# B's first four rows copied from one SBUF partition each to all 128 by DMA, both softplus calls in one stay, four exponentials in a row

## The chip, the cores and the metric

One Trainium2 chip, 8 cores. Each core takes two of the sixteen sequences and runs the same program, with the weights repeated; the cores don't exchange anything. The metric is the device time of the slowest core, in microseconds, as the median of several executions. All data are float32.

## What is computed

For x of 16 sequences of 256 tokens by 128 features:

```
xn  = layernorm(x)
out = x + mamba(xn) + ffn(xn)

mamba:  x_in, z = split(xn @ in_proj.T)          # 256 channels each
        x_in  = silu(causal_conv4(x_in) + conv_b)
        delta_in, B, C = split(x_in @ x_proj.T)   # 256, 16, 16
        delta = softplus(delta_in @ dt_proj.T + dt_b)
        h[t]  = exp(delta[t] * A) * h[t-1] + delta[t] * x_in[t] * B[t]     # 16 states per channel
        y[t]  = sum over states of h[t] * C[t] + D * x_in[t]
        return (y * silu(z)) @ out_proj.T
ffn:    fp4(x) quantises blocks of 16 to 4-bit values and back
        return fp4(silu(fp4(xn) @ fp4(w_gate).T) * (fp4(xn) @ fp4(w_up).T)) @ fp4(w_down).T
```

## The kernel before, in words

A core holds 512 tokens (two sequences). The 256 channels are two halves of 128, one channel to a partition, with the 512 tokens along the free axis. The 16 states of a half are handled one at a time, so there are 32 recurrences; they are grouped in 8 steps `n` of 4 states `j` (steps 0 to 3 are half 0, steps 4 to 7 half 1).

One recurrence is: ScalarE (ACT) writes `exp(dt * A)` to a PSUM bank (`expo`, L327); `dbx = u * B` with `u = dt * x_in` is made, where B is one row of 512 tokens that every partition needs; VectorE (DVE) runs a scan over 512 tokens (`scan`, L550). TensorE (PE) then transposes the state by blocks (L708), ACT copies it out of PSUM (`move_turned`, L334), and PE contracts it with a diagonal layout of C (`sum_states`, L733). Step 7 is not turned: DVE multiplies its states with rows of C (`times_c`, L566) and PE adds them in `join_y`.

The rows of B and C come from one product, `bc_rows` (32 rows of 512, one row on each of partitions 0 to 31), which ACT copies from PSUM (L383). Two ways lead from there to all partitions. For states 0 to 3 of step 0 PE multiplies `bc_rows` by a column of the identity broadcast to 128 columns (`b_over_partitions`, L822) and DVE multiplies `u` with the PSUM bank (`first_dbx`, L539). For all others SyncE (SP) stores `bc_rows` to DRAM (L286), waits for it, and reads each row 128 times into `b_rows` (`spread`, L281, two DMAs of 512 KB for four states); GpSimd (POOL) then makes `dbx` two states at a time (`times_b`, L678). SP's queue holds, in this order: store of `bc_rows`; B of states 4 to 7; four small scatters of C into a zeroed DRAM tensor; B of states 8 to 11; the first half of `c_diag`; B of states 12 to 15; the second half of `c_diag`; B of states 0 to 3 (for step 4); and later C's last four rows.

The order on each engine is written out by hand, and semaphores join the engines. The feed-forward part is threaded into the same queues: weight and activation quantisation before step 0, gate and up products with their silus in step 0, the quantisation of the hidden layer in steps 1 to 6. Among its pieces are POOL's `by_rcp` (L225, after step 3's `dbx`) and `by_scale` (L232, after step 5's), and DVE's `small_scale` (L221), `exponent` (L226), `step_up` (L229) and `step_off` (L230). In step 0 ACT's order is: softplus of half 0 (L380), a table load, the copy of `bc_rows`, two exps, the copies of gateT and upT, two exps, a table load, softplus of half 1 (L388), the copies of downT and xqT, a table load, silus (L407, L410), a table load.

Of the kernel before, what the change touches and what calls it, by code (L numbers as in the profile page):

```python
# [50 lines left out]
def mamba_ffn_program(nc, x, in_proj_w, conv_w, conv_b, x_proj_w, dt_proj_w, dt_proj_b, A_log, D,  # L51
# [11 lines left out]
    with ExitStack() as ctx:  # L63
# [247 lines left out]
        def _(act):  # L311
# [73 lines left out]
            def softplus_1():  # L385
                act.preload_act_table_set("softplus")
                act.wait_ge(made["delta"], 2)
                act.activation(dt[:, 1, :], misc_ps[0][:, :], ACT.Softplus, bias=dtb_col[:, 1:2]).then_inc(dt_done, 1)  # L388

            def move_gate_up(m):  # L390
                act.wait_ge(turned_ffn, m + 1)
                act.copy((gateT, upT)[m][:, :], turn_ps[1 - m][:, 0:HID]).then_inc(moved_ffn, 1)

            def move_down_xq():
                act.wait_ge(turned_ffn, 3)
# [2 lines left out]
                last.then_inc(moved_ffn, 1)
                act.wait_ge(made["xqT"], 1)
                act.copy(xqT[:, :], y_ps[0][:, :]).then_inc(moved["xqT"], 1)  # L400

            def silus():

                act.preload_act_table_set("silu_and_others")
                for i, e in enumerate((1, 0)):
                    act.wait_ge(made["z"], i + 1)
# [17 lines left out]
            for n in range(STEPS):  # L424
                expo(n, 0)
                expo(n, 1)
                if n == 0:
                    move_gate_up(0)
                    move_gate_up(1)
                else:  # L430
# [522 lines left out]
```

## Time and profile before

| | us |
|---|---|
| median of 3 runs (range) | 94.27 (93.72 to 94.54) |
| the profiled execution, its time | 94.59 |
| its span (slowest core, core 5) | 92.8 |
| time outside the span (94.59 - 92.8) | 1.8 |
| spans of the eight cores | 89.9 to 92.8 |
| busy: PE, DVE, ACT, POOL | 71.0, 75.9, 60.1, 52.7 |

All times in the rows are microseconds from the start of the span of core 5. In a timeline a row gives start, length, engine, line, operation, output<-inputs, count, and in brackets the engine's idle time before it with its releaser. "SPq" rows are DMA issues, not transfers. A row of the windows view gives the stretch, its length, the busy time and count of PE, PEld (weight loads), DVE, ACT and POOL, the granted TensorE clock, the DMA share and GB/s; "DMA share" is the mean busy share of the 16 DMA engines and GB/s is what they moved together.

### The profile page before, as it was taken

Reading aid. Unit: us, or ns where it says so; the run is one execution under the profiler, and the core shown is the slowest. Engines: PE = TensorE matmul, PEld = TensorE weight load, DVE = VectorE, ACT = ScalarE, POOL = GpSimd, SP = SyncE. Lnnn points to the kernel's source line nnn. Section 1 sums busy time; section 2 is a strip of 40 time slices with the busy share of each in tenths; the row PEclk is TensorE's granted clock in tenths of the full one; section 3 lists DMA queues with packets and bytes.
Section 4 is the critical chain, followed back from the end, with each engine's and each line's share of the span. In section 5 each row is a group of like instructions: output and inputs, shape, how many; then the busy total and the mean of one; then the engine's idle time right before and its main releaser. Section 6 shows DMA issues by size and latency. Waiting matters only on the chain.

```text
span 92.8 us, 1501 instructions; the slowest of 8 cores (89.9 to 92.8 us)
## 1 busy us (share of the span) xinstructions
PE 71.0 (77%) x569; PEld 48.4 (52%) x569; DVE 75.9 (82%) x99; ACT 60.1 (65%) x105; POOL 52.7 (57%) x33
## 2 busy tenths in 40 slices
PE   3922999979698998985496089299996897998370
PEld 2202476422235544673484068187794796995370
DVE  0005799999998770699999999999999989999960
ACT  5000875978905999997734858868988999772000
POOL 6600006241960799922980779999579999930000
PEclk9999589999999999999957957957999999999999
DMA  0789770000039589878940000039000000000003
GB/s 13 190 207 251 251 307 0 0 0 0 14 101 263 184 309 184 184 177 337 404 161 0 0 7 0 0 72 358 28 0 0 0 0 0 7 0 0 0 0 113
DMA packets 6258, 9.56 MB, mean 103 GB/s; under 512 B 1510, under 2 KB 4556, under 8 KB 6124
## 3 DMA queue, kind: packets, MB, share of 16 engines
q1 hardware_dynamic: 5980, 9.22, 33.1%
q10 hardware_dynamic: 272, 0.26, 1.1%
q8 instruction: 4, 0.07, 0.3%
q14 instruction: 2, 0.02, 0.1%
HBM read 8.07 MB, written 1.41 MB: 102 GB/s over the span
## 4 chain that ended last, share of the span: by engine, by line
POOL 37%; DVE 20%; issue 15%; DMA 14%; ACT 4%; PE 4%; POOLq 3%; DVEq 0%
POOL dbx L678 31%; DMA x_sb<-in_L_attn_x 8%; DMA b_rows<-bc_rows_dram 5%; DVE dbx L566 4%; DVE hs L550 4%; POOL fp_quotients L232 3%; POOL fp_quotients L225 3%; POOLq L63 3%; PE y_ps L795 2%; DVE conv_x L505 2%; DMA bc_rows_dram<-bc_rows 2%; PE misc_ps L868 2%; DVE qx_scale L221 2%; DVE ffn_scale L224 1%; ACT L381 1%
## 5 line engine op out<-in xcount | busy, mean ns | idle before, releaser
L678 POOL TENSOR_TENSOR dbx<-u,b_rows 128x1024 f32<-128x1024 f32 x14 | 34.9, 2531 | 6.9 <-DMA b_rows<-bc_rows_dram 6.3
L550 DVE TENSOR_TENSOR_SCAN hs<-dA_ps,dbx 128x512 f32<-128x512 f32 x32 | 37.0, 1202 | 0.5 <-ACT dA_ps L327 0.3
L708 PE MATMUL turn_ps<-ident,hs 128*128 128x128 f32 x112 | 18.5, 316 | 9.5 <-DVE hs L550 8.9
L327 ACT ACTIVATE dA_ps<-dt,A_col 128x510 f32<-128x510 f32 x32 | 21.8, 695 | 6.0 <-DVE hs L550 5.9
L708 PEld LDWEIGHTS turn_ps<-ident,hs 128*128 128x128 f32 x112 | 15.6, 200 | 12.5 <-DVE hs L550 10.5
L334 ACT COPY hT<-turn_ps 128x512 f32<-128x512 f32 x28 | 15.2, 591 | 2.6 <-PE turn_ps L708 2.4
L733 PE MATMUL y_ps<-hT,c_diag 128*32 128x128 f32 x224 | 9.6, 329 | 0.0
L733 PEld LDWEIGHTS y_ps<-hT,c_diag 128*32 128x32 f32 x224 | 7.6, 152 | 1.4 <-issue 0.5
L225 POOL TENSOR_TENSOR fp_quotients<-fp_values,ffn_scale 128x1120 f32<-128x1120 f32 x1 | 2.1, 2097 | 10.9 <-DVE ffn_scale L223 10.9
L460 DVE BATCH_NORM_STATS2 stats<-x_sb 128x6 f32<-128x128 f32 x4 | 0.9, 280 | 8.0 <-DMA x_sb<-in_L_attn_x 8.0
L232 POOL TENSOR_TENSOR fp_quotients<-fp_quotients,ffn_scale 128x384 f32<-128x384 f32 (+1 forms) x3 | 2.8, 949 | 4.2 <-DVE fp_quotients L230 4.2
L339 ACT ACTIVATE rstd<-meanvar 128x4 f32<-128x4 f32 x1 | 0.2, 205 | 7.3 <-DVE meanvar L463 7.3
L751 PE MATMUL misc_ps<-ident 128*128 128x512 f32 x4 | 3.8, 1101 | 1.5 <-POOL ident L644 1.5
L557 DVE TENSOR_TENSOR fp_values<-fp_values,misc_ps 128x352 f32<-128x352 f32 x3 | 1.6, 520 | 3.6 <-PE misc_ps L745 3.4
L225 POOL TENSOR_TENSOR fp_quotients<-fp_values,qh_scale 128x1408 f32<-128x1408 f32 x1 | 2.6, 2587 | 3.2 <-DVE qh_scale L223 3.2
L566 DVE TENSOR_TENSOR dbx<-hs,b_rows 128x512 f32<-128x512 f32 x4 | 4.1, 1061 | 0.0
L230 DVE SCALAR_TENSOR_TENSOR fp_quotients<-fp_steps,fp_quotients 128x384 f32<-128x384 f32 (+2 forms) x3 | 4.0, 1333 | 0.0
L739 PE MATMUL turn_ps<-ident,dtw_nat 128*128 128x128 f32 x4 | 0.9, 378 | 3.5 <-DMA xp_nat<-in_L_attn_x_proj_w 3.5
L745 PE MATMUL misc_ps<-xnT,convT 128*128 128x512 f32 x8 | 3.6, 592 | 0.0
L232 POOL TENSOR_TENSOR fp_quotients<-fp_quotients,qh_scale 128x1408 f32<-128x1408 f32 x1 | 2.6, 2600 | 1.6 <-DVE fp_quotients L230 1.6
L739 PEld LDWEIGHTS turn_ps<-ident,dtw_nat 128*128 128x128 f32 x4 | 0.5, 166 | 5.1 <-DMA xp_nat<-in_L_attn_x_proj_w 5.1
L863 PE MATMUL misc_ps<-downT,hqT 128*128 128x128 f32 (+1 forms) x24 | 3.0, 274 | 0.0
(143 smaller groups left out, 128.5 us busy)
## 6 DMA issues: line engine op xcount, KB each, us to landing
b_rows<-bc_rows_dram SPq DMA_DIRECT2D x10, 512.0 KB, 5.8
c_diag_dram<-c_diag SPq DMA_DIRECT2D x1, 1024.0 KB, 4.3
c_diag<-c_diag_dram SPq DMA_DIRECT2D x2, 512.0 KB, 9.5
x_sb<-in_L_attn_x SPq DMA_DIRECT2D x1, 256.0 KB, 7.3
dtw_nat<-in_L_attn_dt_proj_w ACTq DMA_DIRECT2D x1, 256.0 KB, 5.2
xp_nat<-in_L_attn_x_proj_w SPq DMA_DIRECT2D x1, 256.0 KB, 7.5
in_nat<-in_L_attn_in_proj_w SPq DMA_DIRECT2D x1, 256.0 KB, 5.6
out<-x_sb SPq DMA_DIRECT2D x2, 128.0 KB, 1.9
```

The source lines that it names most:

```text
L225: by_rcp = lambda eng, sc, src, q: eng.tensor_tensor(blk(q), blk(src), wide(sc, 2), ALU.mult)
L230: step_off = lambda eng, q, stp: eng.scalar_tensor_tensor(out=q, in0=stp, scalar=ROUND, in1=q, op0=ALU.max, op1=ALU.subtract)
L232: by_scale = lambda eng, sc, q: eng.tensor_tensor(blk(q), blk(q), wide(sc, 1), ALU.mult)
L327: act.activation(cols(dA_ps[j % 2][:, :]), cols(dt[:, half, :]), ACT.Exp, scale=A_col[:, half, s:s + 1]).then_inc(exp_done, 1)
L334: act.copy(hT[:, n % 2, 4 * q:4 * q + 4, :].rearrange("p o d -> p (o d)"), turn_ps[q % 2][:, :]).then_inc(hT_moved, 1)
L550: dve.tensor_tensor_scan(out=hs[n % 3][:, TOK * j:TOK * j + TOK], data0=dA_ps[j % 2][:, :], data1=dbx[n % 3][:, j, :], initial=0.0, op0=AL ...
L566: dve.tensor_tensor(prod[:, j, :], hs[(STEPS - 1) % 3][:, TOK * j:TOK * j + TOK], c_rows[:, j, :], ALU.mult).then_inc(multiplied, 1)
L678: pool.tensor_tensor(dbx[n % 3][:, 2 * p:2 * p + 2, :], u[:, half, :].unsqueeze(1).broadcast_to([P, 2, TOK]), b_rows[:, SG * sg + 2 * p:SG ...
L708: last = pe.transpose(turn_ps[q % 2][:, o * P:o * P + P], cols[:, 4 * q + o, :], ident[:, :])
L733: last = pe.matmul(y, lhsT=by_off(c_diag[:, sg, :])[:, off, :], rhs=hT[:, n % 2, off, :], start=False, stop=(n in (NSG - 1, STEPS - 2) and ...
L745: last = pe.matmul(ps, lhsT=l, rhs=r, start=(k == 0), stop=(k == len(lhs) - 1))
L751: pe.matmul(misc_ps[0][:, :], lhsT=ident[:, :], rhs=ident[:, :].unsqueeze(1).broadcast_to([P, TILES, P]), start=True, stop=True)
```

## The change

- On PE the product for `bc_rows` comes first, ahead of both products for delta, and on ACT its copy comes ahead of the softplus; both softplus calls follow back to back, with one table load before and one after.
- States 0 to 3 of B no longer go through PE. SP issues four DMAs of 256 KB (`b_rows[:, s, :] <- bc_rows[s]`), each reading one 2 KB row of one partition 128 times and writing it to all 128 partitions. They stand ahead of the store of `bc_rows` to DRAM in SP's queue. The late spread of states 0 to 3 is dropped.
- DVE's `first_dbx` covers states 0 and 1 from `b_rows`; POOL makes states 2 and 3, as the first item of its `times_b` sequence, and also `u` of half 1 and the sum of prod 0 and 1.
- The four exps of step 0 run in a row, into four PSUM banks (the two `dA_ps` and the two `y_ps`).
- The copies of gateT, upT and xqT go to DVE; downT is turned and copied in steps 1 and 2. The last transposes of y write the order that the gate wants, so that `gate_0` reads plainly. The block maxima of the hidden layer go to PSUM and `small_scale` reads them there.

On SP, after the loads: the names are tensors, `x4` a count of equal rows. Before:

```order
L277 DMA c_diag_dram<-c_diag 128x2048
L286 DMA bc_rows_dram<-bc_rows 32x512
L281 DMA b_rows<-bc_rows_dram 128x1024 x2
L292 DMA c_diag_dram<-bc_rows 4x32x16 x4
L281 DMA b_rows<-bc_rows_dram 128x1024 x2
L297 DMA c_diag<-c_diag_dram 128x1024
L281 DMA b_rows<-bc_rows_dram 128x1024 x2
L299 DMA c_diag<-c_diag_dram 128x1024
L281 DMA b_rows<-bc_rows_dram 128x1024 x4
```

After:

```order
L282 DMA c_diag_dram<-c_diag 128x2048
L293 DMA b_rows<-bc_rows 128x1x512 x4
L295 DMA bc_rows_dram<-bc_rows 32x512
L286 DMA b_rows<-bc_rows_dram 128x1024 x2
L301 DMA c_diag_dram<-bc_rows 4x32x16 x4
L286 DMA b_rows<-bc_rows_dram 128x1024 x2
L306 DMA c_diag<-c_diag_dram 128x1024
L286 DMA b_rows<-bc_rows_dram 128x1024 x2
L308 DMA c_diag<-c_diag_dram 128x1024
L286 DMA b_rows<-bc_rows_dram 128x1024 x2
```

Four transfers out of `bc_rows` itself now stand ahead of the store to DRAM and of all else, and two spreads at the end are gone.

On POOL, from the last weight scaling on. Before:

```order
L232 TENSOR_TENSOR fp_quotients<-fp_quotients,ffn_scale 128x352
L678 TENSOR_TENSOR dbx<-u,b_rows 128x1024 x6
L225 TENSOR_TENSOR fp_quotients<-fp_values,qh_scale 128x1408
L678 TENSOR_TENSOR dbx<-u,b_rows 128x1024 x4
L232 TENSOR_TENSOR fp_quotients<-fp_quotients,qh_scale 128x1408
```

After:

```order
L234 TENSOR_TENSOR fp_quotients<-fp_quotients,ffn_scale 128x352
L678 TENSOR_TENSOR dbx<-u,b_rows 128x1024 x3
L685 TENSOR_TENSOR u<-dt,x_in 128x512
L678 TENSOR_TENSOR dbx<-u,b_rows 128x1024 x4
L227 TENSOR_TENSOR fp_quotients<-fp_values,qh_scale 128x1408
L678 TENSOR_TENSOR dbx<-u,b_rows 128x1024 x4
L234 TENSOR_TENSOR fp_quotients<-fp_quotients,qh_scale 128x1408
```

One pair of `dbx` (states 2 and 3 of step 0) and `u` of half 1 are added ahead of the scaling of the hidden layer.

On DVE, around step 0 (u is `dt * x_in`, hs the scans, fp_values the hidden layer). Before:

```order
L531 TENSOR_TENSOR u<-dt,x_in 128x512 [waits x_done,dt_done]
L230 SCALAR_TENSOR_TENSOR fp_quotients<-fp_steps,fp_quotients 128x736
L539 TENSOR_TENSOR dbx<-u,y_ps 128x512 [waits b_made,u_done0]
L539 TENSOR_TENSOR dbx<-u,misc_ps 128x512 [waits b_made]
L550 SCALAR_TENSOR_TENSOR hs<-dA_ps,dbx 128x512 [waits dbx_first,exp_done] x2
L539 TENSOR_TENSOR dbx<-u,turn_ps 128x512 [waits b_made] x2
L550 SCALAR_TENSOR_TENSOR hs<-dA_ps,dbx 128x512 [waits dbx_first,exp_done] x2
```

After:

```order
L530 TENSOR_TENSOR u<-dt,x_in 128x512 [waits x_done,dt_done]
L532 COPY gateT<-turn_ps 128x352 [waits turned_ffn]
L534 COPY xqT<-turn_ps 128x512 [waits made_xqT]
L536 COPY upT<-misc_ps 128x352 [waits turned_ffn]
L543 TENSOR_TENSOR dbx<-u,b_rows 128x512 [waits b_loaded0_0,u_done0]
L543 TENSOR_TENSOR dbx<-u,b_rows 128x512
L554 SCALAR_TENSOR_TENSOR hs<-dA_ps,dbx 128x512 [waits dbx_first,exp_done] x2
L554 SCALAR_TENSOR_TENSOR hs<-y_ps,dbx 128x512 [waits dbx_done,exp_done]
L554 SCALAR_TENSOR_TENSOR hs<-y_ps,dbx 128x512 [waits exp_done]
```

Where the first two scans waited for PE's broadcast (`b_made`), they now wait for DMA (`b_loaded0_0`), and the next two wait for POOL (`dbx_done`), which waits for DMA in its turn.

The diff, cut to what the prediction speaks of:

```diff
@@ SP
             sp.wait_ge(moved["bc"], 1)
+            for s in range(SG):
+                one_row = bc_rows[s:s + 1, :]
+                sp.dma_start(b_rows[:, s, :], bass.AP(one_row.tensor, one_row.offset, [list(one_row.ap[0]), [0, P], [1, TOK]])
+                             ).then_inc(b_loaded[0][s // 2], 16)
             sp.dma_start(bc_dram, bc_rows[:, :]).then_inc(bc_stored, 16)
...
-            spread(b_rows[:, 0:SG, :], 0, b_loaded[0])
-            sp.wait_ge(dbx_done, PAIRS * NSG)
+            sp.wait_ge(dbx_done, PAIRS * NSG + 1)
@@ ACT
+            act.wait_ge(made["bc"], 1)
+            act.copy(bc_rows[:, :], y_ps[0][0:2 * STATES, :]).then_inc(moved["bc"], 1)
             act.wait_ge(made["delta"], 1)
             act.activation(dt[:, 0, :], y_ps[1][:, :], ACT.Softplus, bias=dtb_col[:, 0:1]).then_inc(dt_done, 1)
+            act.wait_ge(made["delta"], 2)
+            act.activation(dt[:, 1, :], misc_ps[0][:, :], ACT.Softplus, bias=dtb_col[:, 1:2]).then_inc(dt_done, 1)
             act.preload_act_table_set("natural_log_exp_and_others")
-            act.wait_ge(made["bc"], 1)
-            act.copy(bc_rows[:, :], y_ps[0][0:2 * STATES, :]).then_inc(moved["bc"], 1)
...
@@ DVE first_dbx, scan, hidden scale
-                dve.wait_ge(b_made, j + 1)
-                dve.tensor_tensor(dbx[0][:, j, :], u[:, 0, :], b_bank(j)[:, :], ALU.mult).then_inc(dbx_first, 1)
+                    dve.wait_ge(b_loaded[0][0], 32)
+                dve.tensor_tensor(dbx[0][:, j, :], u[:, 0, :], b_rows[:, j, :], ALU.mult).then_inc(dbx_first, 1)
...
-                if n == 0:
+                if m < 2:
                     dve.wait_ge(dbx_first, j + 1)
                 elif j % 2 == 0:
-                    dve.wait_ge(dbx_done, PAIRS * (n - 1) + j // 2 + 1)
+                    dve.wait_ge(dbx_done, PAIRS * n + j // 2)
...
-                        dve.wait_ge(multiplied, 2)
-                        dve.tensor_tensor(prod[:, 0, :], prod[:, 0, :], prod[:, 1, :], ALU.add).then_inc(multiplied, 1)
...
-                        dve.tensor_tensor(u[:, 1, :], dt[:, 1, :], x_in[:, 1, :], ALU.mult).then_inc(u_done[1], 1)
...
-                    small_scale(dve, qh_scale).then_inc(qh_v, 1)
+                    dve.tensor_scalar(qh_scale[:, 1, :], qh_max, 1.0 / 6.0, 1e-12, ALU.mult, ALU.max).then_inc(qh_v, 1)
@@ POOL
-                for p in range(PAIRS):
+                for p in range(1 if n == 0 else 0, PAIRS):
                     if n <= NSG:
-                        pool.wait_ge(b_loaded[sg][p], 16)
+                        pool.wait_ge(b_loaded[sg][p], 16 if sg else 32)
...
-            for n in range(1, STEPS):
+            for n in range(STEPS):
                 times_b(n)
+                if n == 1:
+                    pool.wait_ge(dt_done, 2)
+                    pool.tensor_tensor(u[:, 1, :], dt[:, 1, :], x_in[:, 1, :], ALU.mult).then_inc(u_done[1], 1)
@@ PE
-            def b_over_partitions(s):
-                if s >= 2:
-                    pe.wait_ge(moved_ffn, s - 1)
-                pe.matmul(b_bank(s)[:, :], lhsT=ident[0:2 * STATES, s:s + 1].broadcast_to([2 * STATES, P]), rhs=bc_rows[:, :],
-                          start=True, stop=True).then_inc(b_made, 1)
```

## Rows read from the trace of the kernel before

**Rows 1.** The chain that ended last, in order of time: start, us, what.
```profile
24.56 1.64 DMA bc_rows_dram<-bc_rows
26.19 0.02 issue
26.21 4.34 DMA b_rows<-bc_rows_dram
...
30.68 5.60 POOL dbx L678 x3
36.29 1.34 issue
37.62 2.39 POOL dbx L678
40.01 3.56 issue
```

**Rows 2.** Timeline of ACT, then of PE, around the copy of bc_rows.
```profile
20.41 1.28 ACT L377 ACT_TABLE_LOAD   x1
21.96 0.69 ACT L380 ACTIVATE dt<-y_ps,small_T 128x512 f32<-128x512 f32 x1 [0.26 <-PE y_ps L795]
...
23.96 0.57 ACT L383 COPY bc_rows<-y_ps 32x512 f32<-32x512 f32 x1
24.44 1.29 ACT L327 ACTIVATE dA_ps<-dt,A_col 128x510 f32<-128x510 f32 x2
...
19.96 1.96 PE L795 MATMUL y_ps<-x_in,deltaT 128*128 128x512 f32 x4 [0.53 <-ACT x_in L373]
21.85 1.90 PE L745 MATMUL y_ps<-x_in,small_T 128*32 128x512 f32 x4
```

**Rows 3.** Windows: zero store from 128 partitions, store of bc_rows from 32, last spread.
```profile
11.00:13.00 2.00, 2.00 (x8) 1.63 (x9) 1.97 (x5) 1.64 (x6) 0.00 (x0) 0.64 1.00 414
25.40:25.60 0.20, 0.20 (x2) 0.05 (x1) 0.20 (x1) 0.20 (x1) 0.12 (x1) 1.00 0.96 246
64.00:64.50 0.50, 0.50 (x6) 0.50 (x6) 0.50 (x1) 0.50 (x1) 0.50 (x1) 1.00 1.00 410
```

**Rows 4.** Timeline of POOL in steps 1 to 5.
```profile
30.68 9.33 POOL L678 TENSOR_TENSOR dbx<-u,b_rows 128x1024 f32<-128x1024 f32 x4 [2.72 <-DMA b_rows<-bc_rows_dram]
43.61 4.69 POOL L678 TENSOR_TENSOR dbx<-u,b_rows 128x1024 f32<-128x1024 f32 x2 [3.59 <-DMA b_rows<-bc_rows_dram]
51.52 2.59 POOL L225 TENSOR_TENSOR fp_quotients<-fp_values,qh_scale 128x1408 f32<-128x1408 f32 x1 [3.22 <-DVE qh_scale L223]
```

**Rows 5.** Timeline of DVE, the rows on which the prediction draws.
```profile
37.72 0.52 DVE L557 TENSOR_TENSOR fp_values<-fp_values,misc_ps 128x352 f32<-128x352 f32 x1 [3.45 <-PE misc_ps L745]
...
39.93 2.33 DVE L550 TENSOR_TENSOR_SCAN hs<-dA_ps,dbx 128x512 f32<-128x512 f32 x2
...
53.60 1.05 DVE L608 TENSOR_TENSOR u<-dt,x_in 128x512 f32<-128x512 f32 x1
...
56.83 1.04 DVE L226 TENSOR_SCALAR fp_steps<-fp_quotients 128x1408 int32<-128x1408 int32 x1
...
83.28 0.69 DVE L598 TENSOR_TENSOR dbx<-dbx 128x512 f32<-128x512 f32 x1
83.89 2.33 DVE L550 TENSOR_TENSOR_SCAN hs<-dA_ps,dbx 128x512 f32<-128x512 f32 x2
```

**Rows 6.** ACT in step 0: from the second softplus to the next exp.
```profile
32.13 0.69 ACT L388 ACTIVATE dt<-misc_ps,small_T 128x512 f32<-128x512 f32 x1
...
35.09 1.08 ACT L407 ACTIVATE silu_z<-misc_ps 128x512 f32<-128x512 f32 x2
36.06 0.47 ACT L410 ACTIVATE fp_values<-y_ps 128x352 f32<-128x352 f32 x1
...
38.92 1.30 ACT L327 ACTIVATE dA_ps<-dt,A_col 128x510 f32<-128x510 f32 x2
```

**Rows 7.** The instructions of L221: duration ns min/median/max, first and last start.
```profile
L221 DVE TENSOR_SCALAR ffn_scale<-ffn_scale x1: 198/198/198, 13.5 to 13.5; 128x70 f32<-128x70 f32 x1
L221 DVE TENSOR_SCALAR qh_scale<-qh_scale x1: 2268/2268/2268, 46.1 to 46.1; 128x88 f32<-128x88 f32 x1
```

More of the change, by code:

```diff
@@ L377, in _, with move_down @@
             act.preload_act_table_set("softplus")
+            act.wait_ge(made["bc"], 1)
+            act.copy(bc_rows[:, :], y_ps[0][0:2 * STATES, :]).then_inc(moved["bc"], 1)
             act.wait_ge(made["delta"], 1)
             act.activation(dt[:, 0, :], y_ps[1][:, :], ACT.Softplus, bias=dtb_col[:, 0:1]).then_inc(dt_done, 1)
+            act.wait_ge(made["delta"], 2)
+            act.activation(dt[:, 1, :], misc_ps[0][:, :], ACT.Softplus, bias=dtb_col[:, 1:2]).then_inc(dt_done, 1)
             act.preload_act_table_set("natural_log_exp_and_others")
[L382 to L395 removed]
+            def move_down():
+                act.wait_ge(turned_down, 1)
                 for c, (_, n) in enumerate(HCHUNKS):
                     last = act.copy(downT[0:n, c, :], y_ps[1][0:n, c * P:c * P + P])
[L398 to L400 removed]
+                last.then_inc(moved_down, 1)
             def silus():
                 act.preload_act_table_set("silu_and_others")
[L405 to L406 removed]
+                for e in range(HALVES):
+                    act.wait_ge(made["z"], e + 1)
                     act.activation(silu_z[:, e, :], misc_ps[e][:, :], ACT.Silu).then_inc(moved["z"], 1)
@@ L426, in _ @@
                 expo(n, 1)
[L427 to L430 removed]
+                if n > 0:
                     move_turned(n - 1, 0)
@@ L520, in _ @@
             step_off(dve, *X_[2:]).then_inc(qx_v, 1)
+            step_off(dve, *W_up_down).then_inc(qw_v, 1)
             dve.wait_ge(moved_small, 1)
             dve.wait_ge(moved_deltaT, 1)
-            for q in range(2):
-                last = dve.memset(seqs(dA_ps[q][:, :])[:, :, 0:1], 0.0)
-            last.then_inc(dA_zeroed, 1)
+            dve.wait_ge(moved["bc"], 1)
+            for bank_in in (*dA_ps, y_ps[0]):
+                dve.memset(seqs(bank_in[:, :])[:, :, 0:1], 0.0)
+            dve.wait_ge(dt_done, 1)
+            dve.memset(seqs(y_ps[1][:, :])[:, :, 0:1], 0.0).then_inc(dA_zeroed, 1)
             dve.wait_ge(dt_done, 1)
@@ L531, in _ @@
             dve.tensor_tensor(u[:, 0, :], dt[:, 0, :], x_in[:, 0, :], ALU.mult).then_inc(u_done[0], 1)
-            step_off(dve, *W_up_down).then_inc(qw_v, 1)
+            dve.wait_ge(turned_ffn, 1)
+            dve.tensor_copy(gateT[:, :], gu_bank(0)[:, 0:HID]).then_inc(moved_gu, 1)
+            dve.wait_ge(made["xqT"], 1)
+            dve.tensor_copy(xqT[:, :], turn_ps[0][:, :]).then_inc(moved["xqT"], 1)
+            dve.wait_ge(turned_ffn, 2)
+            dve.tensor_copy(upT[:, :], gu_bank(1)[:, 0:HID]).then_inc(moved_gu, 1)
             def first_dbx(j):
@@ L704, in turn_states @@
                 else:
-                    pe.wait_ge(moved["gate"], 3 - i)
+                    pe.wait_ge(hid_done, 2 - i)
                 cols = hs[n % 3][:, :].rearrange("p (m o) -> p o m", o=OFFS)
@@ L715, in start_y @@
             def start_y(half):
-                if half == 0:
-                    pe.wait_ge(moved["xqT"], 1)
-                else:
-                    pe.wait_ge(hid_done, 2)
+                if half == 1:
+                    pe.wait_ge(moved_down, 1)
                 pe.wait_ge(D_ready, 1)
```

115 lines of the change are left out of this document (54 added, 61 removed).

## The prediction

> **What bounds the kernel now.** I read the chain that ended last first. Between 24.56 and 43.6 it is a chain of data movement: the store of `bc_rows` (1.64), the first spread of B (4.34), three of POOL's products and a part of a fourth at a time, and idle pieces of 1.34 and 3.56 before B's next parts are there [rows 1]. POOL's timeline says the same: it idles 2.72 us before step 1's products and 3.59 us before step 3's, both times for `b_rows` [rows 4]. So all of B sits behind one event, the landing of the store at 26.19, and behind a queue of DMAs in fixed order. After step 3 (43.61) POOL and DVE feed each other: POOL's `by_rcp` at 51.52 waited for DVE, and DVE's `exponent` at 56.83 needs its result [rows 4, 5]. From there DVE has work without a pause worth naming until near the end at 92.8. A microsecond lost by the DMA queue is therefore taken up by slack (the 3.2 us before `by_rcp`, and 2.7 us between its end at 54.11 and the `exponent`) only until this slack is used; beyond it everything slides.
>
> **The change, part by part.**
>
> *When `bc_rows` is ready.* Its product takes the place of delta's first one on PE: start 19.96, 1.96 long [rows 2], so it ends at 21.9. ACT's table load ends at 21.69, so the copy runs from 21.95 and takes its 0.57 as before [rows 2]: `bc_rows` stands at 22.5 instead of 24.5. Two microseconds gained, the best part of the change.
>
> *The four row DMAs, the term that decides.* Each reads one 2 KB row from one partition 128 times: 256 KB, four times, 1,048,576 bytes in all, on SP's queue ahead of all else. How long does that take? No row of before has a transfer out of a single partition, so I bound it from both sides. Lower end: the read of one place costs nothing extra. The last spread of C reads rows of DRAM 128 times over and goes at 410 GB/s with the DMA engines fully busy [rows 3]; then it is 2.6 us. Upper end: one partition gives all 16 engines together no more than one engine alone gets. The zero store out of `c_diag` reads 128 partitions at 414 GB/s at a share of 1.00, so an engine moves 414/16 = 25.9 GB/s [rows 3]; at this rate for all of them together the four rows take 1,048,576/25,900 = 40.5 us. Between the two, the nearest row is the only large read of this very tensor: the store of `bc_rows` to DRAM, out of 32 partitions. At a share of 0.96 it moved only 246 GB/s, so an engine got 246/(0.96 x 16) = 16.0 GB/s, against 25.9 out of 128 partitions and 25.6 into 128 of them [rows 3]. The engines were as busy and moved 0.62 as much: they waited at the source. Fewer source partitions than engines can serve, then, means sharing, and here sixteen engines share one. I take the upper end, 40.5 us.
>
> The Trainium skill (SBUF — State Buffer, section "Door 1: The DMA port swizzle (why `[64,N]` ≈ `[32,N]`)") speaks against the change in the same sense: the rate of a DMA depends on how many of 16 SBUF ports its partitions reach, at 27.2 GB/s a port, and partitions 0 to 3, the four that hold these rows, are all on one port. By that page the four rows would take an estimated 38.5 us, and the time would be 2 us under mine. The store's row agrees with it (32 partitions reach half the ports, and each engine got 0.62 of its rate); that a single port gives no more is shown by no row here.
>
> *What waits behind them.* From issue to data was 0.8 us for the store (24.56 to the busy window from 25.4) [rows 1, 3]. So the rows move from 22.55 + 0.8 = 23.35 to 23.35 + 40.5 = 63.85. The store of `bc_rows` stands behind them on the same DMA queue; it needs another 0.8 from data to its semaphore (25.4 to 26.19): 64.65. Then SP issues the spread of states 4 to 7, at 64.7 instead of 26.21: the whole rest of SP's queue is 38.5 us late. DVE's first `dbx` waits for rows 0 and 1 (about 44), and behind it in DVE's queue stand all scans; POOL's first waits for rows 2 and 3 (about 64), and behind it stands all of POOL. Scans of states 2 and 3 end near 68.7, the four products with up (0.52 each, as at 37.72 [rows 5]) near 71. B of states 4 to 7 lands at 30.55 + 38.5 = 69.1, and states 8 to 11 likewise; POOL needs 2 x 2.35, about 1.1 for u and 2 x 2.35 more, and is through by 79 to 81. B of states 12 to 15 comes at 43.61 + 38.5 = 82.1 [rows 4], later than POOL: the DMA queue still sets the time here.
>
> *From there to the end.* 82.1 + 4.69 for step 3's pair + 2.59 for `by_rcp` [rows 4] = 89.4. DVE has run through its scans by 87 and waits for it (slack used up). From the start of `exponent` to the end of the span was 92.8 - 56.83 = 36.0 [rows 5]; the sum of prod 0 and 1 leaves DVE (83.28 to 83.89, 0.6 [rows 5]), so 35.4. End of span 89.4 + 35.4 = 124.8. With the 1.8 outside the span: 126.6. The profiled run before was 94.59 and the median 94.27, 0.3 less, so I give 126.3.
>
> *What else changes, at nothing or nearly.* Table loads: one fewer, since softplus is one stay. The four exps in a row, copies of gateT, upT and xqT on DVE (about 0.5 each, as ACT took), downT in steps 1 and 2, silus: all are done by about 38 while DVE stands until 44 and again until 66 for B. The cover is the DMA wait; were it gone they would count (next part). `u` of half 1 (1.05, [rows 5]) leaves DVE and lands on POOL before step 2's products, hidden by the wait for B at 82.1. `small_scale` took 2.27 us for 88 columns while POOL worked, where the same operation on 70 columns took 0.20 beside an idle POOL [rows 7]; reading PSUM it may lose the wait, worth up to 2.1 on DVE, which here only makes DVE wait longer for `by_rcp`. If it doesn't, nothing changes either. POOL's sum of two prods sits after its last gating and beside DVE's last scans; bounds 0 and +0.7, I take 0. The gate and y transposes keep their counts: 0, bounds -0.5 and +0.5. The dropped late spread frees DMA time nobody waited for.
>
> **Rivals.**
>
> *A. A single source partition doesn't limit* (faster). Rows take 2.6 us, to 25.9; store landed 26.7, SP's queue 0.5 late instead of 38.5; step 3's products at 44.1, `by_rcp` right behind them at 48.8, done 51.4. On ACT, the second softplus ends near 26.5, a table load 1.28, four exps 2.6, then silu's load, 1.08 + four silus of some 0.36 apart, a load [rows 2, 6], so exp of step 1 is there near 36.3 instead of 39.6 and the scans start at 36.3 instead of 39.93. `exponent` came 16.9 after that; less 1.05 for u and 2.1 for `small_scale` 13.75: DVE is there at 50.1, and waits for 51.4. End 51.4 + 35.4 = 86.8, time 88.6. For it: the spreads out of DRAM run at full rate from one place [rows 3]. Against it: the store out of 32 partitions, at 0.62 of the rate per engine. On the `small_scale` term the Trainium skill (SBUF — State Buffer, "Who interferes with whom") says that VectorE and GpSimd lock each other out of a shared pair of SBUF ports for a whole instruction; rows 7 agree.
>
> *B. The source gives about twice one engine's rate* (slower, but less). The rows take 20.3 us, the queue is 18.3 late, `exponent` is at 69.2: span 104.6, time 106.4. For it: nothing direct; the store's 246 GB/s was a burst too short to show what a partition gives at most.
>
> *C. The DMA doesn't spray: one engine does each row alone.* 256 KB at 25.9 GB/s is again 10.1 us a row, and the time is again 126; only the DMA share tells it from mine, one sixteenth instead of full. Against it: both sides of the transfer count 128 pieces, as all spreads here do.
>
> *D. Even with quick rows, POOL's extra work binds* (within 1%). It has 2.35 + 1.05 more to do before step 3. It decides only if B arrives early; at 44.1 POOL would have 3.6 us of idle to put it into [rows 1]. Time about 93 to 95.
>
> **How the numbers follow.** Forecast 126.3 with C, which gives the same time: 0.84. B: 0.05. A: 0.10. D: 0.01. A measurement of this kernel tells about 1% from no change. Slower by over 1%: 0.84 + 0.05 = 0.89, less 0.01 left for the unknown, 0.88; within 1%: 0.02; faster: 0.10. The range reaches from B's time, 106, to 137: above, the engines may get in each other's way at the source (a quarter more on 40.5 is 10 us).
>
> **What would show it.** Right: after the copy of `bc_rows` near 22.5, a long stretch in which the DMA engines are busy at 25 to 28 GB/s in all; the first `dbx` on DVE near 44, POOL's first near 64, step 3's pair near 82, `exponent` near 89, and DVE idle some 30 us more than before. Wrong: rows 0 and 1 landing within 5 us of their issue (then A), near 34 (B); a long stretch with a DMA share under 0.1 is C; DVE idle long after step 3 would mean that the end part is mis-sized. If the spread after the rows starts long before they end, the DMA queue isn't in order and the 38.5 is wrong.

## The result and the profile after

The changed kernel takes 126.82 us (median of 4 runs, 126.5 to 127.31); the kernel before, on the same chip, 94.41. The ratio is 1.344 (95% interval 1.337 to 1.352): a third slower. The forecast was 126.3. The profiled execution took 126.98 with a span of 125.2 (core 3; the eight cores lie between 123.8 and 125.2). Some executions fall in a second, slower state, in which a die shows a lower granted clock; the ratios and their intervals here and below leave these out, so that a ratio can differ slightly from that of the two medians beside it.

The chain that ended last, which ran through a store of 1.64 and a spread of 4.34 before [rows 1], now holds four DMA issues on SP and a "store" of 23 us:

```profile
22.17 0.58 ACT bc_rows L388
...
22.77 0.54 SPq L293
...
30.45 9.59 SPq L293
...
40.07 23.01 DMA bc_rows_dram<-bc_rows
```

`bc_rows` stands at 22.75, 1.8 earlier than before. The store is not slow itself; it stands behind the four row copies. Windows of the same execution (stretch, length, busy time of PE, PEld, DVE, ACT, POOL, clock, DMA share, GB/s):

```profile
30.00:40.00 10.00, 5.46 (x12) 3.13 (x12) 0.00 (x0) 5.46 (x9) 0.00 (x0) 0.83 0.89 27
50.00:60.00 10.00, 0.00 (x0) 0.00 (x0) 0.00 (x0) 0.00 (x0) 0.00 (x0) 0.50 0.87 27
```

All 16 DMA engines are busy, and together they move 27 GB/s, against 410 in the last spread [rows 3]. In the second window no engine computes. POOL (start, length):

```profile
62.99 2.34 POOL L678 TENSOR_TENSOR dbx<-u,b_rows 128x1024 f32<-128x1024 f32 x1 [35.96 <-DMA b_rows<-bc_rows]
68.01 4.71 POOL L678 TENSOR_TENSOR dbx<-u,b_rows 128x1024 f32<-128x1024 f32 x2 [2.68 <-DMA b_rows<-bc_rows_dram]
...
80.66 4.73 POOL L678 TENSOR_TENSOR dbx<-u,b_rows 128x1024 f32<-128x1024 f32 x2 [0.96 <-DMA b_rows<-bc_rows_dram]
85.34 2.60 POOL L227 TENSOR_TENSOR fp_quotients<-fp_values,qh_scale 128x1408 f32<-128x1408 f32 x1
87.89 11.46 POOL L678 TENSOR_TENSOR dbx<-u,b_rows 128x1024 f32<-128x1024 f32 x4
100.91 2.60 POOL L234 TENSOR_TENSOR fp_quotients<-fp_quotients,qh_scale 128x1408 f32<-128x1408 f32 x1 [1.56 <-DVE fp_quotients L232]
```

And DVE:

```profile
44.47 1.29 DVE L543 TENSOR_TENSOR dbx<-u,b_rows 128x512 f32<-128x512 f32 x2 [16.96 <-DMA b_rows<-bc_rows]
...
65.43 2.34 DVE L554 TENSOR_TENSOR_SCAN hs<-y_ps,dbx 128x512 f32<-128x512 f32 x2 [17.42 <-POOL dbx L678]
...
76.66 0.25 DVE L623 TENSOR_SCALAR qh_scale<-misc_ps 128x88 f32<-128x88 f32 x1
...
87.97 3.01 DVE L228 TENSOR_SCALAR fp_steps<-fp_quotients 128x1408 int32<-128x1408 int32 x1 [0.69 <-POOL fp_quotients L227]
```

DVE waits 17.0 us for rows 0 and 1, then 17.4 for what POOL makes of rows 2 and 3: that is the loss. Step 3's pair is at 80.66 instead of 43.61 [rows 4], 37 us late, and the end 32.4 us late. The exponent instruction took 3.01 us instead of 1.04 [rows 5], starting 0.08 us after a product on POOL.

### The profile page after: what moved, and what is told of

Same layout as the page of the kernel before. It is cut to its first block, busy times and chain, and to the rows that moved or that the text cites. A ratio compares the mean times of both kernels' runs of the same rounds, so it can differ in the third digit from the quotient of the medians.

```text
span 125.2 us, 1491 instructions; the slowest of 8 cores (123.8 to 125.2 us)
## 1 busy us (share of the span) xinstructions
PE 71.2 (57%) x565; PEld 49.9 (40%) x565; DVE 72.3 (58%) x100; ACT 58.0 (46%) x101; POOL 58.2 (46%) x36
## 4 chain that ended last, share of the span: by engine, by line
DMA 31%; POOL 24%; SPq 17%; PE 10%; issue 8%; DVE 5%; ACT 2%; POOLq 0%; DVEq 0%
POOL dbx L678 20%; DMA bc_rows_dram<-bc_rows 18%; SPq L293 14%; DMA b_rows<-bc_rows_dram 7%; DMA conv_col<-in_L_attn_conv_w 5%; PE misc_ps L749 4%; DVE hs L554 3%; PE dA_ps L765 2%; POOL fp_quotients L234 2%; POOL fp_quotients L227 2%; SPq L301 2%; DVE dbx L570 2%; PE misc_ps L850 1%; PE y_ps L743 1%; ACT L385 1%
## 5 line engine op out<-in xcount | busy, mean ns | idle before, releaser
L678 POOL TENSOR_TENSOR dbx<-u,b_rows 128x1024 f32<-128x1024 f32 x15 | 37.3, 2514 | 40.7 <-DMA b_rows<-bc_rows 36.0
L714 PE MATMUL turn_ps<-ident,hs 128*128 128x128 f32 x112 | 19.7, 332 | 41.1 <-DVE fp_values L561 31.2
L554 DVE TENSOR_TENSOR_SCAN hs<-dA_ps,dbx 128x512 f32<-128x512 f32 x30 | 34.7, 1204 | 4.5 <-ACT dA_ps L335 2.9
L335 ACT ACTIVATE dA_ps<-dt,A_col 128x510 f32<-128x510 f32 x30 | 20.6, 701 | 18.0 <-DVE hs L554 18.0
L554 DVE TENSOR_TENSOR_SCAN hs<-y_ps,dbx 128x512 f32<-128x512 f32 x2 | 2.3, 1210 | 17.4 <-POOL dbx L678 17.4
L543 DVE TENSOR_TENSOR dbx<-u,b_rows 128x512 f32<-128x512 f32 x2 | 1.3, 688 | 17.0 <-DMA b_rows<-bc_rows 17.0
L228 DVE TENSOR_SCALAR fp_steps<-fp_quotients 128x1120 int32<-128x1120 int32 (+1 forms) x2 | 4.1, 2070 | 0.7 <-POOL fp_quotients L227 0.7
L749 PE MATMUL misc_ps<-gateT,xqT 128*128 128x352 f32 x4 | 2.7, 834 | 2.3 <-ACT silu_z L406 2.3
L749 PE MATMUL misc_ps<-xnT,inT 128*128 128x512 f32 x6 | 3.9, 758 | 0.0
L765 PE MATMUL dA_ps<-dtwT,xp_nat 128*128 128x256 f32 x8 | 3.4, 571 | 0.0
```

What stands on the lines that cost most here:

```text
L335: act.activation(cols(dA_bank(m)[:, :]), cols(dt[:, half, :]), ACT.Exp, scale=A_col[:, half, s:s + 1]).then_inc(exp_done, 1)
L554: dve.tensor_tensor_scan(out=hs[n % 3][:, TOK * j:TOK * j + TOK], data0=dA_bank(m)[:, :], data1=dbx[n % 3][:, j, :], initial=0.0, op0=ALU. ...
L678: pool.tensor_tensor(dbx[n % 3][:, 2 * p:2 * p + 2, :], u[:, half, :].unsqueeze(1).broadcast_to([P, 2, TOK]), b_rows[:, SG * sg + 2 * p:SG ...
L714: last = pe.transpose(turn_ps[q % 2][:, o * P:o * P + P], cols[:, 4 * q + o, :], ident[:, :])
L749: last = pe.matmul(ps, lhsT=l, rhs=r, start=(k == 0), stop=(k == len(lhs) - 1))
L765: return pe.matmul(dA_ps[0][:, DI * kb:DI * kb + DI], lhsT=xp_nat[:, c, kb * P:kb * P + P], rhs=dtwT[:, c, :], start=(c == 0), stop=(c == 1))
```

## The experiments

Each line of this table compares with the kernel before, run in the same job on the same chip. e1 to e4 ran on one chip, e5 to e8 on a second, e9 to e11 on a third, and the changed kernel in another job again; the kernel before took between 94.41 and 95.28 in these jobs, so that a difference between lines of different jobs is good to about 1 us. e2, e4 and e5 rest on two executions each, e3 on one.

| run | us | before | ratio (95%) |
|---|---|---|---|
| e1 rows from DRAM | 94.26 | 95.11 | 0.991 (0.987 to 0.995) |
| e2 two rows each way | 112.19 | 95.11 | 1.181 (1.175 to 1.186) |
| e3 probe | 142.19 | 95.11 | seven copies added at the end |
| e4 wide source | 93.01 | 95.11 | 0.979 (0.974 to 0.983) |
| e5 rows on ACT's queue | 123.00 | 95.09 | 1.299 (1.286 to 1.312) |
| e6 e1, later exponent | 95.04 | 95.09 | 1.001 (0.996 to 1.005) |
| e7 change, later exponent | 128.15 | 95.09 | 1.353 (1.344 to 1.362) |
| e8 before, later exponent | 97.54 | 95.09 | none given |
| e9 before and three edits | 91.92 | 95.28 | 0.965 (0.960 to 0.971) |
| e10 before, maxima in PSUM | 94.13 | 95.28 | 0.982 (0.972 to 0.992) |
| e11 before, `bc_rows` first | 93.26 | 95.28 | 0.980 (0.973 to 0.986) |

The theory was that 16 DMA engines share one path out of the source partition. The rivals were that a copy from SBUF to SBUF is slow as such, that the repeated source is, that the cost is one of having such a transfer at all, and that other edits carry part of the loss.

### e1: B's first rows from DRAM

```diff
-            for s in range(SG):
-                one_row = bc_rows[s:s + 1, :]
-                sp.dma_start(b_rows[:, s, :], bass.AP(...)).then_inc(b_loaded[0][s // 2], 16)
             sp.dma_start(bc_dram, bc_rows[:, :]).then_inc(bc_stored, 16)
             sp.wait_ge(bc_stored, 16)
+            spread(b_rows[:, 0:SG, :], 0, b_loaded[0])
             spread(b_rows[:, SG:2 * SG, :], SG, b_loaded[1])
...
```

> The changed kernel with one thing undone: B's rows 0 to 3 come from DRAM like the others (store of bc_rows first, then their spread, then the rest of the queue). If the whole loss sits in the four copies out of SBUF: the queue starts again near 24.4 instead of 63.1, with 1 MB more ahead of B of states 4 to 7, so step 3's pair starts near 45, the exponent instruction near 52.5, and the time is 90 to 92 us, 35 under the changed kernel and 2 to 4 under the one before. If the other edits (the copies on VectorE, GpSimd's two extra pieces, the four exps in a row) cost something of their own that the long wait hid: 94 us or more.

Measured 94.26: the whole loss goes with the four copies. But it isn't the 90 to 92 of the first branch; it fell in the second, by which the other edits cost something of their own. POOL and DVE of e1's slowest core:

```profile
46.33 4.72 POOL L675 TENSOR_TENSOR dbx<-u,b_rows 128x1024 f32<-128x1024 f32 x2 [4.76 <-DMA b_rows<-bc_rows_dram]
51.01 2.59 POOL L227 TENSOR_TENSOR fp_quotients<-fp_values,qh_scale 128x1408 f32<-128x1408 f32 x1
```

```profile
53.63 3.01 DVE L228 TENSOR_SCALAR fp_steps<-fp_quotients 128x1408 int32<-128x1408 int32 x1 [2.50 <-POOL fp_quotients L227]
```

The exponent starts 3.2 us earlier than before (56.83) and ends only 1.2 earlier (56.64 against 57.87), because it takes 3.01. The megabyte of rows 0 to 3, now ahead in the queue, has put step 3's pair at 46.33, 2.7 later than before. In e9 below, where the queue starts as early but without this megabyte, the pair is at 42.77.

How much each of these costs can be read from the other cores of the same execution. Core 1 took only 85.9, and core 0 90.2. POOL and DVE of core 1, then DVE of core 0:

```profile
36.53 9.37 POOL L675 TENSOR_TENSOR dbx<-u,b_rows 128x1024 f32<-128x1024 f32 x4
```

```profile
50.36 1.35 DVE L228 TENSOR_SCALAR fp_steps<-fp_quotients 128x1408 int32<-128x1408 int32 x1
```

```profile
52.98 3.03 DVE L228 TENSOR_SCALAR fp_steps<-fp_quotients 128x1408 int32<-128x1408 int32 x1 [0.37 <-POOL fp_quotients L227]
```

And windows of cores 1, 0 and 5 in the stretch behind it:

```profile
68.00:80.00 12.00, 10.46 (x152) 9.27 (x145) 11.68 (x12) 8.54 (x16) 9.16 (x5) 1.00 0.00 1
68.00:80.00 12.00, 10.73 (x119) 9.81 (x122) 11.22 (x11) 11.01 (x22) 12.00 (x6) 1.00 0.01 1
68.00:80.00 12.00, 11.70 (x109) 10.98 (x110) 10.77 (x11) 11.43 (x21) 12.00 (x6) 0.81 0.00 1
```

On core 1 POOL made the four products of steps 2 and 3 without a pause, the exponent came 3.3 us earlier than on core 5 and took 1.35, and TensorE's granted clock was 1.00. From the start of the exponent to the end of the span it took 35.5 us on core 1, 37.2 on core 0 (the long exponent, clock 1.00) and 38.4 on core 5 (the long exponent, clock 0.81). Of the 6.1 us between core 5 and core 1, then, about 3.3 lie ahead of the exponent, 1.7 go with the long exponent and 1.2 with the lower clock. These are single cores of one execution, and six of the eight had both the long exponent and a clock of 0.81. Why B came without a wait on core 1 alone isn't shown.

### e2: two rows out of SBUF, two from DRAM

```diff
-            for s in range(SG):
+            for s in range(2):
                 one_row = bc_rows[s:s + 1, :]
...
             sp.wait_ge(bc_stored, 16)
+            sp.dma_start(b_rows[:, 2:4, :], bc_dram[2:4, :].partition_broadcast(P)).then_inc(b_loaded[0][1], 16)
...
```

> Dose: rows 0 and 1 as in the changed kernel out of SBUF (512 KB), rows 2 and 3 from DRAM after the store. If each row costs the 9.6 us per 256 KB that the changed kernel showed, the queue behind them is 19.2 us less late, and the time is 107 to 109 us. If the cost is one of having such a transfer at all (a mode, a queue that stalls once), not of its bytes: near 126 us. If the fourfold wait comes from rows 2 and 3 alone: near 92 us.

Measured 112.19. SP's first spread:

```profile
43.95 0.33 SPq L297 DMA_DIRECT2D b_rows<-bc_rows_dram  x1
```

In the changed kernel the same place in the queue is at 63.10: two rows less save 19.15 us, 9.6 a row. The cost is proportional to the bytes; the rivals of a single stall fall. The time fell by less (14.6) than the expected 18 to 20, as step 3's pair is at 65.82, only 14.8 earlier. 512 KB of spread stand in the queue in the rows' place, 1.3 us at 410 GB/s; the rest of the difference of 4.3 isn't accounted for.

### e3: the disputed transfer by itself

```diff
             sp.wait_ge(out_stored, 32)
...
+            def source(parts, every, times):
+                return bass.AP(bc_rows[0:1, :].tensor, first, [[step * every, parts], [0, times], [1, TOK]])
...
+            timed(0, yg[:, 0, :], source(1, 1, P))
+            timed(1, yg[:, 1, :], u[:, 0, :])
+            timed(2, probe[0], source(1, 1, P))
+            timed(3, probe[1], source(4, 1, 32))
+            timed(4, probe[2], source(4, 8, 32))
+            timed(5, probe[3], source(16, 1, 8))
+            timed(6, probe[4], source(16, 2, 8))
```

> The kernel before, with seven copies of 256 KB appended after the output is stored, each waited for before the next; only their own times matter. (0) one partition of bc_rows read 128 times into 128 partitions of SBUF; (1) 128 partitions of SBUF into 128 of SBUF; (2) as 0 but into DRAM; (3) partitions 0 to 3, each read 32 times, into DRAM; (4) the same from partitions 0, 8, 16 and 24; (5) partitions 0 to 15, each 8 times; (6) partitions 0, 2, ... 30, each 8 times. Theory (a group of neighbouring partitions has one path out, about 27 GB/s): 0, 2 and 3 take about 9.6 us + 2, 4 a quarter of it (2.4 + 2), 5 the same 2.4 + 2, 6 half of that (1.2 + 2), 1 about 0.6 + 2. Rival, each partition has its own path: 3 is as quick as 4, and 5 as 6. Rival, SBUF to SBUF is slow as such: 1 is as slow as 0, and 2 is quick. Rival, a source that repeats is slow by its step of zero: 0 and 2 to 6 all slow.

The issues on SP, each of which waited for the one before to land, so that the distance between starts is the time of one copy:

```profile
91.91 0.59 SPq L320 DMA_DIRECT2D yg<-bc_rows  x1
103.06 0.53 SPq L320 DMA_DIRECT2D yg<-u  x1
105.42 0.57 SPq L320 DMA_DIRECT2D probe_dram<-bc_rows  x1
116.58 0.74 SPq L320 DMA_DIRECT2D probe_dram<-bc_rows  x1
128.55 0.64 SPq L320 DMA_DIRECT2D probe_dram<-bc_rows  x1
132.80 0.59 SPq L320 DMA_DIRECT2D probe_dram<-bc_rows  x1
137.05 0.57 SPq L320 DMA_DIRECT2D probe_dram<-bc_rows  x1
```

256 KB took: one partition into SBUF 11.15; 128 partitions into SBUF 2.36; one partition into DRAM 11.16; partitions 0 to 3, 11.97; partitions 0, 8, 16 and 24, 4.25; partitions 0 to 15, 4.25; the sixteen even ones about 3.0 (137.05, 0.57 and a wait of 2.4). Windows inside copies 0, 3, 4, 5, 6 and 1, in this order (columns as above):

```profile
94.00:102.00 8.00, 0.00 (x0) 0.00 (x0) 0.00 (x0) 0.00 (x0) 0.00 (x0) 0.50 0.82 26
...
118.00:127.00 9.00, 0.00 (x0) 0.00 (x0) 0.00 (x0) 0.00 (x0) 0.00 (x0) 0.50 0.23 26
130.00:132.00 2.00, 0.00 (x0) 0.00 (x0) 0.00 (x0) 0.00 (x0) 0.00 (x0) 0.50 0.26 102
134.00:136.50 2.50, 0.00 (x0) 0.00 (x0) 0.00 (x0) 0.00 (x0) 0.00 (x0) 0.50 0.84 102
138.40:139.40 1.00, 0.00 (x0) 0.00 (x0) 0.00 (x0) 0.00 (x0) 0.00 (x0) 0.50 0.96 209
104.30:104.80 0.50, 0.00 (x0) 0.00 (x0) 0.00 (x0) 0.00 (x0) 0.00 (x0) 0.50 1.01 393
```

This decides it. Copy 1 rules out SBUF to SBUF; copy 2 rules out the destination; copy 4, with a step of zero and at 102 GB/s, rules out the repetition. Copies 3 and 4 differ in nothing but which four partitions are read: neighbours together give 26 GB/s, as much as one alone, and four that lie 8 apart give four times that. The narrow thing is a path shared by neighbours, not the partition. The DMA share in both is about a quarter (0.23 and 0.26), four of the 16 engines, so that copy 4 alone would leave open whether its 102 GB/s are the limit of four paths or of four engines. Copy 5 settles it: nearly all engines are busy (0.84), and partitions 0 to 15 still give 102. The Trainium skill (SBUF — State Buffer, "Door 1: The DMA port swizzle (why `[64,N]` ≈ `[32,N]`)") gives these groups of partitions and 27.2 GB/s for each of the 16 ports; by it copies 3, 4, 5 and 6 have 1, 4, 4 and 8 ports. The trace agrees, at 26, 102 and 102 GB/s, and at 209 for copy 6, whose window is only 1 us long.

### e4: the same copies from a wide source

```diff
+            sp.wait_ge(x_done, 2)
...
-                sp.dma_start(b_rows[:, s, :], bass.AP(...)).then_inc(b_loaded[0][s // 2], 16)
+                sp.dma_start(b_rows[:, s, :], x_in[:, 0, :]).then_inc(b_loaded[0][s // 2], 16)
```

> The changed kernel, its four row copies at their place and of their size, but each reads 128 partitions of x_in once instead of one partition of bc_rows 128 times; B of states 0 to 3 has wrong values, so this part of the computation is changed. If the single source partition is what costs: the four take about 2.6 us, the store follows at once, step 3's pair starts near 44, and the time is 88 to 91 us. If 1 MB from SBUF to SBUF ahead of the queue costs what it did whatever its source: near 126 us.

This kernel leaves out the spreading of B's rows 0 to 3: states 0 to 3 are computed with wrong values. Measured 93.01: at the same place in the queue and with the same bytes written, 33.8 us go with the source alone. It missed the expected 88 to 91. The first spread is issued at 27.20, a microsecond later than before, and the ones after it land later than I took: step 3's products are at 46.26 and 48.92 instead of about 44, and the exponent took 3.04. Why the spreads were slower (5.8 us from issue to POOL's start, 4.5 before) is not settled; on the eight cores of the kernel before, POOL's first product of step 1 itself starts anywhere between 28.83 and 31.85.

### e5: the row copies on another queue

```diff
...
+            act.wait_ge(moved["bc"], 1)
+            for s in range(SG):
...
+                act.dma_start(b_rows[:, s, :], bass.AP(...)).then_inc(b_loaded[0][s // 2], 16)
```

> The changed kernel, but the four row copies are issued from ScalarE's queue, so that the store of bc_rows and all that follows on SP's queue no longer stand behind them in one line. The rows themselves still need 38 us (near 63). If the lateness of the rest is the order of one queue: the store lands within a few us, step 1's and 2's B are there by the time the rows are, GpSimd runs its pieces without a pause from 63 (2.35 + 4.7 + 1.3 + 4.7 + 4.7) and ends step 3's pair near 81 instead of 85.3, time 122 to 123 us. If the DMA engines are blocked whatever the queue: step 3's pair at 80.7 as in the changed kernel, time 126 to 127.

On SP's queue the four copies are gone. Measured 123.00 as expected. The store lands by 24.27 (63.10 in the changed kernel), POOL runs almost without a pause from the rows on. SP's first two spreads, and then POOL:

```profile
24.27 5.99 SPq L286 DMA_DIRECT2D b_rows<-bc_rows_dram  x2
```

```profile
63.06 6.96 POOL L679 TENSOR_TENSOR dbx<-u,b_rows 128x1024 f32<-128x1024 f32 x3 [36.70 <-DMA b_rows<-bc_rows]
...
81.18 2.59 POOL L227 TENSOR_TENSOR fp_quotients<-fp_values,qh_scale 128x1408 f32<-128x1408 f32 x1
```

So the order of one queue explains about 4 us (85.34 against 81.18 for `by_rcp`), and the rows themselves the rest.

### e6, e7, e8: does the collision on the exponent eat the gain?

```diff
-                    if n == 3 and j == 1:
+                    if n == 3 and j == 3:
                         dve.wait_ge(qh_p, 1)
                         exponent(dve, *H_[2:]).then_inc(qh_v, 1)
-                    if n == 3 and j == 3:
+                    if n == 4 and j == 1:
                         dve.wait_ge(qh_v, 6)
...
```

This edit stands in e6 on top of e1's, in e7 alone on the changed kernel, in e8 alone on the kernel before.

> As e1 (rows from DRAM), and VectorE's exponent instruction stands after the fourth scan of step 3 instead of the second, step_up after the second scan of step 4. In e1 VectorE idled 2.5 us for GpSimd's by_rcp with two scans ready to run, its exponent then took 3.01 us instead of 1.04, TensorE idled 8.3 us behind it and ran the rest at a granted clock of 0.80. If that stall is where e1's gain over the kernel before went: two scans fill the idle time, and the time is 90.5 to 92 us. If GpSimd's chain (by_rcp, four products, by_scale) sets the end whatever VectorE does: within 0.5 us of e1, 94.

> The changed kernel with the same move of the exponent instruction and nothing else. There it took 3.01 us beside GpSimd's product that had started 0.08 us before it. If my end term (35.4 us from its start to the end of the span, 37.2 measured) was short for this collision: the collision goes and the time falls by 1 to 3 us, to 124 to 126. If it was short for something else (TensorE's clock, late transfers): 126.5 to 127.

> The kernel before with the same move and nothing else. There VectorE came to the exponent 2.7 us after by_rcp had ended, so nothing waits: 94 to 95 us, no difference from the kernel before. A gain of 1 us or more would mean that the move helps by itself and that e6's gain is not e1's recovered stall.

All three missed. Moving the exponent does not bring e1's gain back. e6 is no faster than e1, e7's ratio of 1.353 is not below the change's 1.344, and e8 lost about 2.4 us where I saw nothing at stake. POOL of e8:

```profile
70.40 2.60 POOL L232 TENSOR_TENSOR fp_quotients<-fp_quotients,qh_scale 128x1408 f32<-128x1408 f32 x1 [5.33 <-DVE fp_quotients L230]
```

`by_scale` waits 5.33 us for DVE's `step_off`, where it waited 1.56 in the kernel before (this is e8's slowest core; four of the eight have the long wait, the others 1.64 or so): the three DVE steps of the hidden layer stand on the path to it, and moving the first later moves it. Nor did the move end the collision: the exponent still took 3.05 us in e7 (89.06, POOL's product from 88.98). What the collision itself costs is therefore not shown by these three runs; the cores of e1 put it at about 1.7 us.

### e9, e10, e11: the change's other edits, without its DMA copies

e11 puts the product and the copy of `bc_rows` first; e10 keeps the maxima in PSUM; e9 has both and `u` of half 1 on POOL. PE spreads the first four rows in all of them.

```diff
+            act.wait_ge(made["bc"], 1)
+            act.copy(bc_rows[:, :], y_ps[0][0:2 * STATES, :]).then_inc(moved["bc"], 1)
             act.wait_ge(made["delta"], 1)
...
-                    small_scale(dve, qh_scale).then_inc(qh_v, 1)
+                    dve.tensor_scalar(qh_scale[:, 1, :], qh_max, 1.0 / 6.0, 1e-12, ALU.mult, ALU.max).then_inc(qh_v, 1)
...
```

> The kernel before, with PE still spreading B's first four rows, and three edits of the change: the product and copy of bc_rows ahead of delta and the first softplus; the hidden layer's maxima in PSUM, so that small_scale reads them there; u of half 1 on GpSimd after step 1's products. If the change's parts other than the copies out of SBUF are worth what the prediction's rival A gave them (2.0 us for the queue, 2.1 for small_scale, 1.05 for u, partly beside each other): 91 to 92.5 us. If the end is bound by something they don't touch: 94 or more.

> The kernel before with one edit, the maxima of the hidden layer in PSUM. small_scale took 2.27 us there beside GpSimd's product and 0.25 in the changed kernel. If VectorE's chain to by_rcp sets the time (GpSimd idled 3.22 us for it), by_rcp starts near 49.5 instead of 51.5 and the time falls by 1.5 to 2 us, to about 92.5 to 93.5. If it is covered: within 0.5 us.

> The kernel before with one edit, the product and copy of bc_rows first. SP's queue starts 2 us earlier and step 3's pair near 41.6 instead of 43.6, but by_rcp waits for VectorE until 51.5 in either case, and the first softplus and the exps are 1.9 us later. If VectorE's chain sets the time: 94 to 95 us, no difference. If the DMA queue set it in the kernel before: 2 us faster, 93.

e9 took 91.92 us, 3.5% less than the kernel before (0.960 to 0.971), and is the best version here. e1, against its own kernel before, gained 0.9%: what it has beyond e9 (B's first rows through the queue and POOL, the four exps in a row, the copies on DVE) takes 2.6% back. e10 gained 1.8%, but this rests on two executions and the interval reaches from 0.8 to 2.8%; `by_rcp`, expected near 49.5, is at 50.84 on the slowest core of its profile, where TensorE's granted clock was 0.828. For e11 the first branch, in which DVE's chain sets the time, meant no difference, the second 2 us; it gained 2.0%. POOL of e11:

```profile
42.52 4.70 POOL L678 TENSOR_TENSOR dbx<-u,b_rows 128x1024 f32<-128x1024 f32 x2 [2.14 <-DMA b_rows<-bc_rows_dram]
50.44 2.59 POOL L225 TENSOR_TENSOR fp_quotients<-fp_values,qh_scale 128x1408 f32<-128x1408 f32 x1 [3.22 <-DVE qh_scale L223]
```

And DVE of e11:

```profile
45.81 1.47 DVE L221 TENSOR_SCALAR qh_scale<-qh_scale 128x88 f32<-128x88 f32 x1
```

`small_scale` ends at 47.28, and POOL's pair ended at 47.22. In the kernel before it ended at 48.36 (46.09 + 2.27) and the pair at 48.30 [rows 4, 7]. Its length isn't work: it runs until POOL's product is over. Core 3 of the kernel before shows the other case. Its pair stands at 43.57, 0.04 from core 5's, but there `small_scale` ran at the border of the pair's two products:

```profile
45.81 0.21 DVE L221 TENSOR_SCALAR qh_scale<-qh_scale 128x88 f32<-128x88 f32 x1
```

```profile
49.18 2.59 POOL L225 TENSOR_TENSOR fp_quotients<-fp_values,qh_scale 128x1408 f32<-128x1408 f32 x1 [0.88 <-DVE qh_scale L223]
```

`by_rcp` waited 0.88 instead of 3.22, and this core's span was 90.5 instead of 92.8. So on the slowest core the 3.2 us before `by_rcp` were not slack for the DMA queue. B's landing set the pair, the pair's end released `small_scale`, and `by_rcp` came 3.2 us behind that (48.30 to 51.52 there, 47.22 to 50.44 here). This accounts for 1.1 us of e11's 2.0%; the rest isn't traced. With the maxima in PSUM `small_scale` takes 0.25, as DVE's row of e9 shows:

```profile
46.14 0.25 DVE L622 TENSOR_SCALAR qh_scale<-misc_ps 128x88 f32<-128x88 f32 x1
```

## Why the prediction was right, and where it was not

- **The row copies.** Predicted 40.5 us at 25.9 GB/s; measured 39.4, from `bc_rows` at 22.75 and 0.8 for the issue to POOL's product on the last rows at 62.99. This was the deciding choice, the upper bound, and e3 shows it was right for the reason given, that all engines share the source's path, except that the path belongs to a group of neighbouring partitions and not to one. The 38.5 that the prediction worked out from the Trainium skill (SBUF — State Buffer, "Door 1: The DMA port swizzle (why `[64,N]` ≈ `[32,N]`)") was as near, 0.9 below. The row that led to the choice, the store out of 32 partitions at 246 GB/s in a window of 0.2 us, was a burst: copy 6 of e3, out of the even ones of the same 32 partitions, gave 209 over 1 us, 13.6 GB/s for each busy engine and not 16.0.
- **`bc_rows` ready.** 22.5 predicted, 22.75 measured.
- **What waits behind.** SP's first spread was put at 64.7 and came at 63.10; step 3's pair at 82.1, came at 80.66. e2 and e4 confirm this, and e5 shows that the order of one queue makes 4 us of it, which the prediction didn't separate.
- **The end.** Predicted 35.4 us from the exponent's start to the end of the span; measured 125.2 - 87.97 = 37.2. The term was too small by 1.8. From the exponent to `by_scale` it is 12.9 instead of 11.0, which is the exponent's 3.01 instead of 1.04: I let it start freely beside POOL, which had just begun a product. Core 1 of e1, where it took 1.35, needed 35.5 for the whole stretch, and core 0, where it took 3.03, 37.2.
- Two errors cancelled, 1.4 us in the start of the exponent and 1.8 behind it: the queue was less late, the end longer. That the total is off by only 0.5 us is luck to this extent.
- **Edits at nothing.** Under the DMA wait they were, as far as the total shows: e1, which keeps them, brings all 32 us back. `small_scale` did fall from 2.27 to 0.25. The 0.6 of the prod sum came off: `by_scale` to the end is 24.3 against 25.0 before.
- **Slack.** The step "a microsecond lost by the DMA queue is taken up by slack (the 3.2 us before `by_rcp`)" was wrong for the slowest core, as e11 and core 3 of the kernel before show: those 3.2 us were the wait for `small_scale`, which itself waited for the pair. It made no difference to the forecast, in which the slack was used up anyway, but it hid what the change had to offer.
- **Rivals.** A is out (its 88.6 was also too good for the slowest core: e4, with quick copies, took 93.0). B is out, e3 shows a single rate. C is out: the DMA share was 0.89 at 27 GB/s, not a sixteenth. D was told of quick rows, and e1 at 94.3 lies in its band, but not for D's reason: on e1's slowest core POOL idled 4.76 us for B before step 3, so its extra work didn't bind there. The cores of e1 give 3.3 us to what lies ahead of the exponent, 1.7 to the exponent and 1.2 to TensorE's clock.

## What to carry to other kernels

Before replacing a trip through DRAM by a copy inside SBUF, count the source's partitions: 128 reads of one row went out of one narrow path at 27 GB/s, where a DRAM row read 128 times went at 410. A transfer put ahead of others on a queue is paid by all behind it. And an instruction that is far longer than its twin on a similar shape may be waiting inside its own bar: look at what ends at the same instant on the neighbouring engine before calling the idle time after it slack. And when only the slowest core's profile disappoints, read the others of the same execution: they can differ in just the terms that are in doubt.

## What the runs showed of the hardware that was not expected

An issue can take long. SP needed 17.26 us to issue the four row copies (some 0.5 each elsewhere) and 9.68 for the store behind them:

```profile
22.77 17.26 SPq L293 DMA_DIRECT2D b_rows<-bc_rows  x4
40.07 9.68 SPq L295 DMA_DIRECT2D bc_rows_dram<-bc_rows  x1
```

In e5 it was ScalarE that stood 17.31 us in the same four issues, with its softplus behind them; issuing a slow transfer from a computing engine would have cost that engine, had it not been waiting anyway.

With the slow copies on one queue and spreads on another, the engines took from both: 78 GB/s together between 34 and 44 in e5, against 27 in the changed kernel:

```profile
34.00:44.00 10.00, 2.68 (x3) 1.02 (x4) 2.19 (x5) 3.96 (x6) 0.00 (x0) 0.50 1.00 78
```

On VectorE a `tensor_scalar` with both operands in SBUF, issued during a product of GpSimd, ended within 0.06 us of that product's end (47.28 and 47.22; 48.36 and 48.30).
